# One kernel, all five engines' instruction lists put in another order

## The chip, the cores and the metric

One core of a Trainium2 chip (trn2). The metric is the device time of one execution in microseconds. The kernel before was timed three times; the median is 172.73 us (172.65 to 173.1 us). A profile is one further execution, recorded by the hardware profiler.

## What is computed

One transformer block over eight batches `x[b]` of 128 rows by 256 columns in float32. The rows are heads times head dimension (8 heads of 16), the columns are both the queries and the keys, and key and value come from the same context tensor:

```python
x = x + cross_attention(layernorm(x), ctx, ctx, k_length)
x = x + mixture_ffn(layernorm(x), w_router, w_fc, w_proj)
```

The attention scores of batch b are scaled by a constant times the logarithm of `k_length[b]`, then softmax over the 256 keys. The FFN has two experts of 1024 hidden units, the activation is the square of a leaky ReLU with slope 0.5, and each row takes the one expert that the router prefers, times its softmax weight.

## The kernel before

Five engines run lists of their own, written out by hand: SyncE (`@block.sync`, line 211) issues most transfers, GpSimd (`@block.gpsimd`, called POOL in the profile), ScalarE (`@block.scalar`, ACT), VectorE (`@block.vector`, DVE) and TensorE (`@block.tensor`, PE). Each list begins behind small functions, one per step, and each function first waits for the semaphores of the data it reads and of the buffers that it overwrites. An engine works its list strictly in order: an entry that waits holds all that stand behind it. No planner runs in the kernel; the order of the calls is all there is.

To keep float32 precision at the speed of the rounded float32 format, operands are split into a rounded part (`_hi`, made by ScalarE) and a remainder (`_lo`, made by VectorE or POOL), and products are made in three parts.

**Attention, one batch b after the other.** `load_x` and `load_kv` bring x and the context. VectorE makes mean and variance (`x_moments`, three stages), ScalarE `x_ln` and `x_rstd`, VectorE a Newton step in two stages (`x_newton`) and `q_normalise`; then `q_part_hi` on ScalarE and `q_part_lo` on VectorE. `stack_q` and `stack_k` copy the parts, by transfers on SyncE's queue, into `q_st` and `k_st`. For batch 0 alone TensorE does this for q (`q_permute`, with selectors that POOL fills from the constants in `fill_sel`; the results are put in place by ScalarE's and VectorE's `q_put`). TensorE makes the scores in four parts g (`scores_qk`, line 1265), VectorE takes a row maximum of each (`row_max`, line 813, from PSUM), splits the four (`split_max_hi`, line 826, and `split_max_lo`, line 831), TensorE transposes them (`max_transpose`, line 1301), ScalarE copies them out (`max_rows`, lines 503 and 506). With the maxima subtracted inside the product, TensorE makes the scores the other way round (`scores_kq`, line 1318), ScalarE takes the exponential of each (`exp`, line 514), TensorE multiplies with the values (`values`, line 1342, in two halves). From batch 4 on the maxima are put into `q_st` by a transfer (`stack_max`, with `stack_pick` and `clear_max` as its preparation). VectorE then turns and divides (`pv_turn`, `den_inverse`, `attention_out`, `attention_turn`) and adds x (`x2_sum`, with x loaded once more by `keep`).

**FFN, in four groups g of two batches.** A second layer norm (`x2_moments`, `y_ln`, `y_rstd`, `x2_newton`, `x2_normalise`), TensorE's `x_transpose`, its parts (`xt_part_hi`, `xt_part_lo`), and then sixteen chunks: `ffn1` (line 1358, six matmuls), for each two chunks `leaky` and `square_hi` on ScalarE, `square` on POOL and `square_lo` on VectorE (line 921), and `ffn2` (line 1388, six matmuls). `expert_out` weighs the result into `y`; `router`, `neg_logit`, `neg_abs`, `coef_exp`, `coef_sum`, `top_weight` and `coefs` make the weights; `store` writes. The weights come in eight pieces each (`load_weights(w, n)`), are rounded by ScalarE (`split_w`), and their remainders are made by POOL for the first product and by VectorE (`split_w_lo`) for the second.

TensorE's list also holds 50 calls `warm(k)` and two `fill(n)`, which multiply a block of zeros into a scratch bank; the scheme needs no result of them. Each call is recorded as two matmuls.

Of the waits, the steps use these most:

```python
def keep(b):
    wait(sp, s_x2, b - 1)
...
def y_ln(b):
    act.wait_ge(s_yvar, b + 1)
...
def max_rows(b):
    j = b % 2
    act.wait_ge(s_mt, b + 1)
...
def stack_max(q, b):
...
    q.wait_ge(s_mrows, b + 1)
...
```

So `keep(b)` waits for `x2_sum(b - 2)`, `y_ln(b)` for `x2_moments(b, 2)`, `max_rows(b)` for `max_transpose(b)` and `stack_max(b)` for `max_rows(b)`.

Of the kernel before, what the change touches and what calls it, by code (L numbers as in the profile page):

```python
# [25 lines left out]
def build(nc, x, ctx_kv, ctx_t, w_router, w_fc_t, w_proj_t, consts, out):  # L26
# [3 lines left out]
    with ExitStack() as stack:  # L30
# [181 lines left out]
        def _(sp):  # L212
# [25 lines left out]
            load_v(0)  # L238
            stack_k(sp, 1, 0)
            stack_k(sp, 1, 1)  # L240
            stack_q(sp, 1, 0)
            stack_q(sp, 1, 1)
            load_x(sp, 3)
            stack_k(sp, 1, 2)
            stack_q(sp, 1, 2)
            load_weights(sp, 0, 1)
            keep(0)
            load_weights(sp, 0, 2)
            load_weights(sp, 0, 3)
            load_x(sp, 4)  # L250
            load_weights(sp, 0, 4)
            load_weights(sp, 0, 5)
            load_weights(sp, 0, 6)
            load_kv(sp, 3)
            load_x(sp, 5)
            stack_q(sp, 2, 0)
            stack_k(sp, 2, 0)
            stack_q(sp, 2, 1)
            stack_k(sp, 2, 1)
            stack_k(sp, 2, 2)  # L260
            stack_q(sp, 2, 2)
            load_v(1)
            load_v(2)
            load_weights(sp, 0, 7)
            load_x(sp, 6)
            keep(1)
            load_weights(sp, 1, 0)
            stack_k(sp, 3, 0)
            load_v(3)
            stack_q(sp, 3, 0)  # L270
            stack_k(sp, 3, 1)
            stack_k(sp, 3, 2)
            stack_q(sp, 3, 1)
            stack_q(sp, 3, 2)
            load_weights(sp, 1, 1)
            load_kv(sp, 4)
            load_weights(sp, 1, 2)
            load_kv(sp, 5)
            keep(2)
            load_weights(sp, 1, 3)  # L280
            load_x(sp, 7)
            load_weights(sp, 1, 4)
            stack_pick(sp, 0)
            stack_q(sp, 4, 0)
            stack_k(sp, 4, 0)
            stack_k(sp, 4, 1)
            stack_q(sp, 4, 1)
            stack_k(sp, 4, 2)
            stack_q(sp, 4, 2)
            load_weights(sp, 1, 5)  # L290
            load_kv(sp, 6)
            load_v(4)
            load_weights(sp, 1, 6)
            load_weights(sp, 1, 7)
            load_v(5)
            keep(3)
            stack_q(sp, 5, 0)
            stack_k(sp, 5, 0)
            stack_k(sp, 5, 1)
            stack_k(sp, 5, 2)  # L300
            stack_q(sp, 5, 1)
            stack_max(sp, 4)
            stack_pick(sp, 1)
            stack_q(sp, 5, 2)
            load_kv(sp, 7)
            load_v(6)
            load_v(7)
            stack_q(sp, 6, 0)
            stack_k(sp, 6, 0)
            stack_k(sp, 6, 1)  # L310
            clear_max(sp, 6)
            stack_q(sp, 6, 1)
            stack_max(sp, 5)
# [1393 lines left out]
```

## Time and profile before

| | us |
|---|---|
| median of three runs | 172.73 |
| lowest and highest | 172.65, 173.1 |
| span of the profiled execution | 170.4 |
| TensorE busy | 161.4 (95%) |
| VectorE busy | 129.2 (76%) |
| ScalarE busy | 97.0 (57%) |
| POOL busy | 58.6 (34%) |

The span runs from the first to the last instruction of the profiled execution; the times of the runs also hold what lies around it. A matmul's recorded length includes its way through the array, so that the next one of a row of matmuls starts earlier than the one before it ends; the price of a unit is read from starts. The granted TensorE clock is 0.999 of full over the span. The chain that ended last lies on TensorE for 75% of the span and on VectorE for 11%.

### The profile page before, as it was taken

How to read it: one execution, taken by the hardware profiler on the slowest of the kernel's cores; microseconds unless marked ns; L12 is line 12 of the kernel's file. 1: busy time of each engine (PE TensorE's matmuls, PEld its weight loads, DVE VectorE, ACT ScalarE, POOL GpSimd, SP SyncE). 2: the span in 40 equal slices, each digit the busy share in tenths (PEclk: the TensorE clock that was granted, in tenths of full speed). 3: DMA queues.
4: the chain of work that ended last, by engine and by line, in shares of the span. 5: the costliest groups of instructions: out<-in, count | busy, mean ns of one | idle time of the engine just before them, and what ended most of it. 6: DMA issues, size and time to landing. Idle time of an engine off the chain costs nothing.

```text
span 170.4 us, 4075 instructions
## 1 busy us (share of the span) xinstructions
PE 161.4 (95%) x1494; PEld 139.9 (82%) x1494; DVE 129.2 (76%) x301; ACT 97.0 (57%) x181; POOL 58.6 (34%) x68
## 2 busy tenths in 40 slices
PE   7998887899999989999989999999999999999992
PEld 7986745487698869896978798969879999999991
DVE  7799987999898999995999867953179875056442
ACT  4444979558659956957346526943794065335220
POOL 7331544630322420372521260405023253136330
PEclk9999999999999999999999999999999999999999
DMA  4577857794468054004501460002010000010001
GB/s 120 167 241 246 259 190 233 217 292 126 143 229 251 3 161 120 14 19 139 174 0 62 125 189 4 0 0 67 0 62 0 4 0 0 4 61 0 0 4 62
DMA packets 18883, 16.98 MB, mean 100 GB/s; under 512 B 1776, under 2 KB 18672, under 8 KB 18864
## 3 DMA queue, kind: packets, MB, share of 16 engines
q1 hardware_dynamic: 18144, 16.00, 30.3%
q10 hardware_dynamic: 720, 0.73, 1.5%
q8 instruction: 12, 0.20, 0.5%
q14 instruction: 7, 0.06, 0.1%
HBM read 8.72 MB, written 1.05 MB: 57 GB/s over the span
## 4 chain that ended last, share of the span: by engine, by line
PE 75%; DVE 11%; issue 4%; SPq 3%; ACT 3%; DMA 2%; DVEq 0%; ACTq 0%
PE hp L1358 25%; PE ops L1388 22%; PE pv L1342 6%; PE stp L1318 6%; PE ops L1273 5%; DVE negm L813 5%; PE snp L1265 3%; DMA x_raw<-x 2%; ACT probs L514 2%; DVE a_lo L921 2%; PE ops L1376 2%; PE pv L1376 1%; PE stp L1324 1%; PE pv L1398 1%; PE snp L1301 1%
## 5 line engine op out<-in xcount | busy, mean ns | idle before, releaser
L378 POOL TENSOR_TENSOR a_buf<-l_buf 128x512 f32<-128x512 f32 x32 | 35.7, 1119 | 77.8 <-DVE a_lo L921 44.6
L514 ACT ACTIVATE probs<-stp,scale_b 128x1024 f32<-128x1024 f32 x30 | 33.4, 1114 | 14.8 <-PE stp L1318 11.3
L1358 PE MATMUL hp<-xt_hi,wfc_hi 128*128 128x256 f32 x128 | 37.2, 291 | 0.0
L813 DVE TENSOR_REDUCE negm<-snp 128x4 f32<-128x1024 f32 x28 | 34.1, 1218 | 3.6 <-PE snp L1265 3.4
L1358 PE MATMUL hp<-xt_hi,wfc_lo 128*128 128x256 f32 x128 | 35.8, 279 | 0.0
L1358 PE MATMUL hp<-xt_lo,wfc_hi 128*128 128x256 f32 x128 | 35.7, 279 | 0.0
L522 ACT ACTIVATE l_buf<-hp 128x512 f32<-128x512 f32 x32 | 18.8, 594 | 23.7 <-PE hp L1358 17.0
L921 DVE TENSOR_TENSOR a_lo<-a_buf,a_hi 128x512 fp32r<-128x512 f32 x32 | 26.2, 831 | 7.6 <-ACT a_hi L529 6.2
L1358 PEld LDWEIGHTS hp<-xt_hi,wfc_hi 128*128 128x128 f32 x128 | 24.0, 188 | 2.1 <-issue 1.0
L1388 PE MATMUL ops<-wproj_hi,a_hi 128*128 128x256 f32 x112 | 23.6, 292 | 0.5 <-DVE wproj_lo L953 0.5
L1358 PEld LDWEIGHTS hp<-xt_hi,wfc_lo 128*128 128x128 f32 x128 | 24.1, 188 | 0.0
L1358 PEld LDWEIGHTS hp<-xt_lo,wfc_hi 128*128 128x128 f32 x128 | 24.1, 188 | 0.0
L1388 PE MATMUL ops<-wproj_hi,a_lo 128*128 128x256 f32 x112 | 22.3, 281 | 0.0
L1388 PE MATMUL ops<-wproj_lo,a_hi 128*128 128x256 f32 x112 | 22.3, 281 | 0.0
L529 ACT ACTIVATE a_hi<-l_buf 128x512 fp32r<-128x512 f32 x32 | 19.7, 625 | 2.2 <-PE ops L1388 2.1
L1388 PEld LDWEIGHTS ops<-wproj_hi,a_hi 128*128 128x128 f32 x112 | 17.1, 188 | 2.1 <-issue 1.1
L1273 PE MATMUL ops<-blank 128*128 128x128 f32 x100 | 17.0, 321 | 1.1 <-DVE blank L808 1.1
L1388 PEld LDWEIGHTS ops<-wproj_hi,a_lo 128*128 128x128 f32 x112 | 17.2, 188 | 0.0
L1388 PEld LDWEIGHTS ops<-wproj_lo,a_hi 128*128 128x128 f32 x112 | 17.2, 188 | 0.0
L1318 PE MATMUL stp<-q_st,k_st 64*128 64x256 f32 x120 | 16.1, 319 | 1.0 <-ACT probs L514 0.8
L1273 PEld LDWEIGHTS ops<-blank 128*128 128x128 f32 x100 | 14.7, 224 | 2.7 <-DVE blank L808 1.1
L1342 PE MATMUL pv<-probs,v_one 128*32 128x256 f32 x256 | 16.8, 385 | 0.0
(112 smaller groups left out, 237.2 us busy)
## 6 DMA issues: line engine op xcount, KB each, us to landing
k_st<-k_hi SPq DMA_DIRECT2D x16, 128.0 KB, 2.1
wfc_raw<-w_fc_t SPq DMA_DIRECT2D x8, 256.0 KB, 4.4
wproj_raw<-w_proj_t SPq DMA_DIRECT2D x8, 256.0 KB, 3.5
q_st<-q_hi SPq DMA_DIRECT2D x14, 128.0 KB, 2.1
x_raw<-x SPq DMA_DIRECT2D x8, 128.0 KB, 3.0
k_st<-k_lo SPq DMA_DIRECT2D x8, 128.0 KB, 2.4
v_raw<-ctx_t SPq DMA_DIRECT2D x8, 128.0 KB, 2.6
x_keep<-x SPq DMA_DIRECT2D x8, 128.0 KB, 2.7
```

The source lines that it names most:

```text
L378: pool.tensor_tensor(a_buf[d % 2][:, :, :], l_buf[d % 2][:, :, :], l_buf[d % 2][:, :, :], ALU.mult).then_inc(s_a, 1)
L514: act.activation(probs[g][:, :, :, :], pair[:, :, :].rearrange("p e (c n) -> p e c n", c=KC), ACT.Exp, scale=scale_b[:, b:b + 1]).then_inc ...
L522: act.activation(l_buf[d % 2][:, :, :], hp[:, d % 2, :].rearrange("p (c n) -> p c n", c=2), ACT.Prelu, alpha=0.5).then_inc(s_l, 1)
L529: act.activation(a_hi[d % NA][:, :, :], l_buf[d % 2][:, :, :], ACT.Square).then_inc(s_ahi, 1)
L813: dve.tensor_reduce(negm[b % 2][:, :, :, g].rearrange("p c e -> p e c"), pair[:, :, :].rearrange("p e (c n) -> p e c n", c=KC), AX.X, ALU. ...
L921: dve.tensor_tensor(a_lo[d % NA][:, :, :], a_buf[d % 2][:, :, :], a_hi[d % NA][:, :, :].bitcast(f32), ALU.subtract).then_inc(s_alo, 1)
L1265: last = pe.matmul(pair[:, e, qc * KEYS:(qc + 1) * KEYS], q_st[j][rows, g, qc * P:(qc + 1) * P], k_st[j][rows, g, :], start=(qc == 0), sto ...
L1273: pe.matmul(ops_[:, 0:P], blank[:, :], blank[:, :], start=True, stop=True, skip_group_check=True)
L1318: last = pe.matmul(pair[:, e, kc * DIM:(kc + 1) * DIM], k_st[j][rows, g, kc * P:(kc + 1) * P], q_st[j][rows, g, :], start=(kc == 0), stop= ...
L1342: last = pe.matmul(pv[32 * g:32 * g + 32, e * DIM:(e + 1) * DIM], v_one[j][:, kc * HEADS + h, :], probs[h // 2][:, h % 2, kc, :], start=(e ...
L1358: last = pe.matmul(hp[:, d % 2, half], wfc[w][:, kc, c * P:(c + 1) * P], xt[:, kc, :], start=(c % 2 == 0 and kc == 0 and w == 0 and xt is ...
L1388: last = pe.matmul(ops_[:, t * DIM:(t + 1) * DIM], a[d % NA][:, c % 2, t * P:(t + 1) * P], wproj[w][:, c, :], start=(c % CH == 0 and part ...
```

## The change

The calls of all five lists are put in another order. None is added or dropped, no function is changed, and the load of ScalarE's activation table stays first in its list. Each engine's results are used in the same way; only what stands ahead of what differs. The parts that the prediction speaks of:

```diff
 # SyncE
             load_x(sp, 0)
             load_x(sp, 1)
+            load_weights(sp, 0, 0)
+            load_weights(sp, 0, 1)
+            load_weights(sp, 0, 2)
             stack_k(sp, 0, 0)
             stack_k(sp, 0, 1)
             stack_k(sp, 0, 2)
+            keep(1)
+            load_kv(sp, 2)
+            keep(0)
             load_x(sp, 2)
-            load_kv(sp, 2)
-            load_weights(sp, 0, 0)
...
             load_v(2)
+            load_v(3)
+            keep(2)
             load_x(sp, 6)
...
+            stack_max(sp, 4)
+            load_v(5)
             load_weights(sp, 1, 6)
             load_weights(sp, 1, 7)
...
 # GpSimd
+            place_v(5)
+            split_k(6)
             square(0, 4)
             square(0, 5)
...
 # ScalarE
+            load_consts()
             load_kv(act, 0)
-            load_consts()
-            load_kv(act, 1)
             k_part_hi(0)
             x_ln(0)
             x_rstd(0)
+            pick_rows()
+            split_w(0, 0)
             q_part_hi(0)
+            len_log()
             x_ln(1)
             x_rstd(1)
+            load_kv(act, 1)
+            q_put()
...
             x_ln(2)
+            x_ln(3)
             x_rstd(2)
+            x_rstd(3)
             exp(0, 0)
...
+            leaky(0, 5)
+            y_ln(2)
+            y_rstd(2)
             x_ln(7)
+            k_part_hi(6)
+            coef_exp(0)
+            max_rows(4)
+            y_ln(3)
+            y_rstd(3)
+            exp(4, 0)
...
 # VectorE
             x_moments(0, 0)
+            len_float()
             x_moments(0, 1)
...
             row_max(0, 0)
-            q_part_lo(1)
             row_max(0, 1)
             row_max(0, 2)
             row_max(0, 3)
+            x_moments(2, 0)
             split_max_hi(0)
+            x_moments(2, 1)
             split_max_lo(0)
-            x_moments(2, 0)
-            x_moments(2, 1)
+            q_part_lo(1)
...
+            row_max(1, 3)
+            split_max_hi(1)
             x_moments(4, 0)
-            row_max(1, 3)
             x_moments(4, 1)
-            split_max_hi(1)
-            q_part_lo(2)
+            x_moments(4, 2)
+            x_moments(5, 0)
             split_max_lo(1)
...
             row_max(2, 1)
-            x2_moments(0, 1)
             x_moments(6, 0)
...
             row_max(2, 2)
...
+            row_max(3, 3)
+            split_max_hi(3)
+            split_max_lo(3)
             x_newton(5, 0)
...
+            neg_logit(3)
+            neg_abs(3)
+            coef_sum(3)
+            xt_part_lo(3)
             square_lo(2, 4)
...
 # TensorE
             q_permute(0)
+            q_permute(1)
+            scores_qk(0, 0)
+            scores_qk(0, 1)
             warm(12)
-            q_permute(1)
...
             values(0, 0)
             values(0, 1)
+            warm(35)
+            warm(36)
             max_transpose(1)
+            warm(37)
+            warm(38)
+            warm(39)
             scores_kq(1, 0)
...
             warm(45)
             warm(46)
             warm(47)
+            fill(2)
+            warm(48)
+            warm(49)
+            max_transpose(2)
             scores_kq(2, 0)
...
             values(2, 0)
+            ffn1(0, 0)
+            max_transpose(3)
+            ffn1(0, 1)
             values(2, 1)
+            scores_kq(3, 0)
...
+            scores_qk(5, 0)
+            scores_kq(4, 0)
+            ffn2(0, 4)
+            x_transpose(1)
...
```

## Rows read from the trace of the kernel before

**Rows 1.** Windows: stretch, its length, busy us (instructions) by engine, PEclk, DMA share, GB/s.
```profile
80.00:90.00 10.00, 9.33 (x89) 8.19 (x82) 9.08 (x15) 4.32 (x8) 4.17 (x4) 1.00 0.31 85
...
110.00:120.00 10.00, 10.00 (x102) 8.24 (x101) 4.60 (x10) 4.61 (x8) 3.23 (x4) 1.00 0.11 29
```

**Rows 2.** Chain of waits that ended last, in order of time: start us, us, what.
```profile
99.46 0.70 PE hp L1358 x6
100.16 2.13 PE ops L1388 x18
...
103.00 0.44 PE snp L1265 x4
103.43 0.24 PE stp L1318 x4
...
112.37 2.05 PE pv L1342 x32
```

**Rows 3.** Timeline, 0 to 10 us: start us, us, engine line op, out<-in [idle <-releaser].
```profile
0.74 1.31 SPq L153 DMA_DIRECT2D x_raw<-x  x2
...
1.47 0.85 ACTq L451 DMA_DIRECT2D cst<-consts  x1
...
3.25 0.43 DVE L744 BATCH_NORM_STATS2 xst<-x_raw 128x6 f32<-128x256 f32 x1
...
5.04 0.41 DVE L775 TENSOR_SCALAR q_f<-x_raw,xmv,xsc 128x256 f32<-128x256 f32 x1
...
5.22 0.51 POOL L351 CAST a_hi<-cst 128x256 fp32r<-128x256 f32 x1 [1.41 <-DMA cst<-consts]
...
5.49 0.42 ACT L476 ACTIVATE q_hi<-q_f 128x256 fp32r<-128x256 f32 x1 [0.93 <-DVE q_f L775]
...
8.07 0.50 PE L1265 MATMUL snp<-k_st,q_st 64*128 64x256 f32 x4
```

**Rows 4.** Timeline, 10 to 20 us, ScalarE.
```profile
10.96 0.61 ACT L546 ACTIVATE pick<-cst 128x512 fp32r<-128x512 f32 x1
...
15.80 1.11 ACT L514 ACTIVATE probs<-stp,scale_b 128x1024 f32<-128x1024 f32 x1 [0.57 <-PE stp L1324]
```

**Rows 5.** Landing of the first FFN's weight pieces, from the tile's view.
```profile
DMA to landing us min/median/max: 2.8/4.4/4.8
```

**Rows 6.** Landing of the eight kv loads, from the tile's view.
```profile
DMA to landing us min/median/max: 2.6/2.9/4.6
```

**Rows 7.** Timeline, 20 to 32 us.
```profile
24.83 0.39 PE L1318 MATMUL hp<-q_st,k_st 64*128 64x256 f32 x2 [0.57 <-ACT mx L503]
...
27.28 0.59 SPq L153 DMA_DIRECT2D x_raw<-x  x1
...
31.36 0.43 DVE L744 BATCH_NORM_STATS2 xst<-x_raw 128x6 f32<-128x256 f32 x1 [0.33 <-DMA x_raw<-x]
```

**Rows 8.** Timeline, 32 to 45 us.
```profile
33.60 2.05 PE L1273 MATMUL ops<-blank 128*128 128x128 f32 x16
...
37.40 1.11 ACT L514 ACTIVATE probs<-stp,scale_b 128x1024 f32<-128x1024 f32 x1
```

**Rows 9.** Timeline, 45 to 60 us.
```profile
48.69 0.17 DVE L831 TENSOR_TENSOR nm_r<-negm,nm_r 128x16 fp32r<-128x16 f32 x1
...
50.40 0.39 PE L1318 MATMUL stp<-q_st,k_st 64*128 64x256 f32 x2
```

**Rows 10.** Timeline, 60 to 75 us.
```profile
62.28 0.66 SPq L206 DMA_DIRECT2D q_st<-mx  x1
...
67.06 0.40 PE L1318 MATMUL stp<-q_st,k_st 64*128 64x256 f32 x4
```

**Rows 11.** Timeline, 75 to 90 us.
```profile
79.43 0.39 PE L1301 MATMUL snp<-cst,nm_r 128*32 128x128 f32 x2
...
86.47 0.47 PE L1388 MATMUL ops<-wproj_hi,a_hi 128*128 128x256 f32 x2 [0.54 <-DVE wproj_lo L953]
...
88.60 0.40 PE L1318 MATMUL stp<-q_st,k_st 64*128 64x256 f32 x4
```

More of the change, by code:

```diff
@@ L608, in _ @@
             exp(2, 1)
+            k_part_hi(4)
+            exp(2, 2)
             xt_part_hi(0)
+            k_part_hi(5)
+            q_part_hi(4)
+            split_w(0, 7)
             split_w(1, 0)
-            x_rstd(6)
-            exp(2, 2)
-            k_part_hi(4)
+            split_w(1, 1)
             exp(2, 3)
+            split_w(1, 2)
+            max_rows(3)
             leaky(0, 0)
             square_hi(0, 0)
-            q_part_hi(5)
-            leaky(0, 1)
-            split_w(1, 1)
@@ new lines, in _ @@
+            den_inverse(2)
+            router(0)
+            router(1)
+            attention_out(2)
+            row_max(4, 0)
+            q_normalise(5)
+            split_w_lo(1, 2)
+            attention_turn(2)
+            row_max(4, 1)
+            square_lo(0, 0)
+            square_lo(0, 1)
+            row_max(4, 2)
+            x2_sum(2)
+            x2_moments(2, 0)
+            q_part_lo(5)
+            neg_logit(0)
+            pv_turn(3)
+            x2_moments(2, 1)
+            den_inverse(3)
@@ L1102, in _ @@
+            x_moments(7, 1)
+            x_newton(6, 1)
+            x_moments(7, 2)
             x2_sum(3)
+            x2_moments(2, 2)
             x2_moments(3, 0)
@@ L1147, in _ @@
+            row_max(6, 3)
+            x2_sum(4)
+            x2_moments(4, 0)
+            neg_logit(1)
+            split_max_hi(6)
+            x2_moments(4, 1)
             neg_abs(1)
-            row_max(6, 3)
-            split_max_hi(6)
+            x2_moments(4, 2)
             split_max_lo(6)
+            q_part_lo(7)
+            pv_turn(5)
             coef_sum(1)
-            pv_turn(5)
-            top_weight(1)
-            x2_moments(4, 1)
-            coefs(1)
             den_inverse(5)
-            x2_moments(4, 2)
@@ L1557, in _ @@
-            ffn2(0, 14)
             ffn2(0, 15)
+            ffn1(1, 5)
             scores_qk(6, 1)
             scores_kq(5, 1)
+            values(4, 1)
+            ffn1(1, 6)
+            scores_kq(5, 2)
+            scores_qk(6, 2)
             ffn1(1, 7)
             ffn1(1, 8)
-            scores_kq(5, 2)
-            scores_qk(6, 2)
             ffn2(1, 0)
+            scores_qk(6, 3)
+            scores_kq(5, 3)
+            values(5, 0)
+            ffn2(1, 1)
             ffn1(1, 9)
-            scores_kq(5, 3)
@@ L1568, in _ @@
-            scores_qk(6, 3)
-            values(5, 0)
             values(5, 1)
             max_transpose(6)
+            ffn2(1, 2)
             ffn1(1, 10)
-            ffn2(1, 1)
-            ffn2(1, 2)
+            ffn1(1, 11)
+            ffn1(1, 12)
+            ffn1(1, 13)
             ffn2(1, 3)
             ffn2(1, 4)
-            ffn1(1, 11)
+            scores_qk(7, 0)
+            scores_kq(6, 0)
             ffn2(1, 5)
```

685 lines of the change are left out of this document (301 added, 384 removed).

## The prediction

> **What bounds the kernel now.** I read the windows table first, for TensorE's busy time by stage. From 80 us on TensorE is nearly full and from 110 us on it is full [rows 1]; 80 to 90 us is the last stretch with a visible hole. Then the chain of waits: its last 78 us are TensorE instructions one behind the other, and they give the prices of the units of work [rows 2]: 0.70 us for one hidden chunk of the first FFN product (`ffn1`), 2.13 us for three of the second (`ffn2`, 0.71 each), 2.05 us for one batch of `values`, 0.67 us for a `scores_qk` and a `scores_kq` together. All engines keep the same entries, so TensorE's own work is the same before and after. The end moves only by what TensorE loses while it waits or runs `warm` fillers, and by when that work can begin. The waits lie in the first half, where attention is a ladder: scores, four maxima on VectorE, transpose, second scores, four exponentials, values. So I followed the ladder in the new order through the timelines, with the durations of the trace, and compared the two orders at points of equal TensorE work. A delay that is left when the hole at 80 to 90 us has been passed goes into the end one for one, since nothing is idle behind it.
>
> **The start.** Before, VectorE has the first batch's q at 5.04 us, ScalarE rounds it at 5.49 us, and the first scores run at 8.07 us [rows 3]. Three edits work on this. (a) ScalarE issues the constants before kv(0), and `len_float`, which needs them, stands ahead of `x_moments(0, 1)`. Before, the constants were issued at 1.47 us behind kv(0) and used by POOL at 5.22 us, 3.7 us later, for which POOL waited [rows 3]; as the first issue I let them land like the first x did, 2.5 us after its issue (0.74 to 3.25 us), so `len_float` costs its own 0.2 us, and up to 1.0 us if they again need 3.7. (b) ScalarE must now round `pick` and the first weight piece before `q_part_hi(0)`: 0.61 us for `pick`, and as much for the weight piece, which has the same 128x512 elements [rows 4]. It can begin them after `x_rstd(0)`, at about 5.0 us. The weight is now issued third on SyncE's queue, at about 2.05 us where the two x issues end, and a weight lands 2.8 to 4.8 us after its issue [rows 5]: 4.9 to 6.9 us. At the early end q is rounded at 6.2 us (+0.7), at the late end at 7.5 us (+2.0); I take 6.5 us (+1.0), since this piece is issued with little ahead of it. (c) The three weights stand ahead of the stacking of k(0), and kv(0) is issued 0.7 us later. A kv lands 2.6 to 4.6 us after its issue [rows 6], so by 4.1 to 6.1 us; I take 4.2, the short end, as x and kv had it at the start. The moved fillers cost nothing here: `warm(12)` no longer parts the two permutes, which gives some 0.2 us back, and `warm(18)` to `warm(27)` are over before the maxima are. First scores then at about 8.9 us: **+0.8 us**.
>
> **Batch 0 to 2.** `q_part_lo(1)` leaves the row of maxima (0.4 us back), while two moments of x(2) go between `split_max_hi(0)` and `split_max_lo(0)` or ahead of them, and `exp(0, 0)` waits for both x(3) logarithms: first exponential at 16.6 us, where it was 15.80 [rows 4], +0.8. In batch 1 the lower half of the maximum is put behind moments of x(4) and x(5), two of which take 0.43 us each, and TensorE has `warm(35)` and `warm(36)` ahead of `max_transpose(1)` and three more behind it. Its transpose comes after `values(0, 1)` in both orders, so the fillers lie on the path: first scores of batch 1 against k at 26.4 us, where they were at 24.83 [rows 7], +1.6. In batch 2 some of it comes back, since VectorE needs 1.2 us for each of four maxima anyway, and the six `warm` and the `fill(2)` ahead of `max_transpose(2)`, 16 matmuls, cost about what 16 cost before, 2.05 us [rows 8], and end when the maxima end. On the way lies a new wait: `keep(2)` stands on SyncE's queue ahead of `load_x(6)`, and waits for `x2_sum(0)` at about 28 us. x(5), issued at 27.28 us, was used at 31.36 us, 4.1 us later [rows 7], and VectorE waited 0.33 us for it; x(6), issued at about 28.8 us, comes at 31.8 to 32.9 us, with `x_moments(6, 0)` in front of `row_max(2, 2)`: nothing to 0.6 us. First exponential of batch 2 at 38.5 us, before 37.40 [rows 8]: **+1.1 us**.
>
> **Batch 3 and the first FFN.** Here the new order gains. `split_max_lo(3)` follows its maxima at once, and the weight splits and the router stand behind it: 46.3 us instead of 48.69. TensorE's `scores_kq(3, 0)` comes at 48.6 us instead of 50.40 [rows 9]. But by then TensorE has done two chunks of `ffn1`, where it had done six, and one of `ffn2`; four chunks and one, 3.5 us of work, are still owed. Net **+1.7 us**. Next is batch 4. On ScalarE `max_rows(4)` now stands behind `y_ln(2)`, `x_ln(7)`, `k_part_hi(6)` and `coef_exp(0)`. `y_ln(2)` needs `x2_moments(2, 2)`, which VectorE reaches only after `x2_sum(3)`, some 64.5 us. So the row of maxima is written at 65.6 us; before, SyncE could send it at 62.28 us [rows 10]. Behind it wait `exp(4, 0)` on ScalarE, and on SyncE `load_v(5)` and two weight pieces behind `stack_max(4)`. POOL, with `place_v(5)` ahead of `split_k(6)` and `square(0, 4)`, stands until v(5) is there, at about 69 us; TensorE wants that square only at 78 us. `scores_kq(4, 0)` comes 2.7 us or more after the sending, at about 68.8 us, before 67.06 [rows 10]. Both have then done 20 FFN chunks: **+1.7 us**, of which TensorE stands 0.8 us visibly.
>
> **The hole at 80 to 90 us.** At `max_transpose(5)` both orders have done 31 chunks and half of `values(4)`: 79.43 us before [rows 11], 80.9 after, +1.5. From there to the end of `scores_kq(5, 1)`, at 89.0 us (88.60 + 0.40), the old order spends 9.6 us on 8.4 us of work (six `ffn2` and two `ffn1` chunks, half of `values`, two pairs of scores and a transpose of some 0.3 us): it waits 0.54 us for `wproj_lo`, and the rest goes in smaller gaps [rows 11]. In the new order the last weight splits are done a little before TensorE asks, and the scores of batch 6 are launched some 1.4 us earlier. I let it win back 0.7 of the 1.2 us, not all, because its VectorE margins there are only 0.6 to 0.8 us. **+0.8 us** is left.
>
> **The tail** is full in both orders. `xt_part_lo(3)` now waits behind `coef_sum(3)`, and so for ScalarE's `coef_exp(3)`; three chunks of `ffn2` [rows 2] hide it nearly to the end, and if they don't, 0 to 0.5 us. I take 0. The last entries are those of before. Sum: 170.4 + 0.8 = 171.2 us of span. The profiled execution's span lies 2.3 us below the median of 172.73 us; with the same lead and end, **173.5 us**.
>
> **A rule against the start.** The constants' 3.7 us against the 2.5 us of x(0) [rows 3] show transfers of two queues delaying each other. The Trainium skill, DMA: Bandwidth & Descriptors, section Issuing engines are not separate DMA queues, says that transfers issued by SyncE and ScalarE run on the same engines and interleave. By that rule kv(0) shares with 768 KB of weights, and the case below that puts it at the long end would be the sum; the trace agrees as far as the constants go, and shows no kv beside three weights.
>
> **The rivals.**
> - *Parity* (0.20): the tight margins at 80 to 90 us hold and all 1.2 us come back, and the start costs 0.5 less. 0.8 − 0.5 − 0.5 is about 0: 172.5 us. For it: no TensorE wait is visible behind 88.60 us [rows 11].
> - *The earlier ladder wins* (0.30), the case on the other side. One mechanism: batch 3's maximum is turned 2.4 us sooner [rows 9], and all later batches stay ahead of the FFN, so TensorE never stands between 50 and 88 us. It decides if `max_rows(4)` comes no later than about 63.5 us, so that `scores_kq(4, 0)` is not waited for. Then 0.8 us visible wait and the 0.5 us left in the hole go, and 0.8 − 0.8 − 0.5 − 0.7 of smaller gaps gives 171.5 us. Against it: `y_ln(2)` stands in front.
> - *Late transfers* (0.17): kv(0) or the weight at its long end [rows 5, 6] gives 1.0 us more at the start, and x(6) 0.6 us: 175.1 us. For it: three weights, two x and the constants in flight together; against: short landings at the start before.
> - My forecast (0.33): 173.5 us, from 173.3 to 174.5.
>
> **How the numbers follow.** Slower is forecast plus late transfers, 0.50; within 0.3% (0.52 us, about what a measurement of this kernel tells from no change) is parity, 0.20; faster 0.30. The likeliest single time is 173.5 us. The range takes in the middle of the faster case and the late transfers with 0.5 us of tail: 171.3 to 175.7 us. The forecast's own range is 173.3 to 174.5 us.
>
> **What would show it.** Right: the first scores near 8.9 us; q's rounding waiting for `pick` and the weight piece; `scores_kq(1, 0)` near 26.4 us; `scores_kq(3, 0)` earlier than 50.40 us with two `ffn1` chunks done; a TensorE wait for the row of maxima near 68 us; no wait for `wproj_lo`. Wrong: first scores within 0.3 us of 8.07, or `max_rows(4)` before 63.5 us, would take the delay away; waits of TensorE behind 90 us would mean that VectorE or ScalarE has become the bound in the tail, which I price at nothing.

## The result, and the profile after

The changed kernel takes 178.73 us (median of 4 runs, 176.79 to 180.37), the kernel before 172.91 us beside it: a ratio of 1.030, 95% interval 1.024 to 1.036. (Medians are of all executions; ratios and intervals leave out the slow ones, which lie over 1.5% above the fastest of the same kernel.) Forecast were 173.5 us and at most 175.7. The profiled execution, the fastest of the four, took 176.79 us with a span of 175.0 us, 4.6 us more than the 170.4 of before. The runs of the new order also lie further apart than those of the old one, so in what follows differences under about 1 us between the times of two new orders are not read.

The windows of the changed kernel come first (the columns are those of [rows 1]): three of 2 us from 8 us on, then four of 10 us.

```profile
8.00:10.00 2.00, 1.45 (x12) 1.28 (x14) 1.73 (x6) 1.30 (x3) 0.00 (x0) 0.89 0.84 272
10.00:12.00 2.00, 2.00 (x14) 1.78 (x13) 1.59 (x2) 0.90 (x3) 0.00 (x0) 0.50 0.78 244
12.00:14.00 2.00, 2.00 (x17) 1.75 (x16) 0.89 (x2) 1.02 (x3) 1.73 (x4) 0.76 1.04 339
...
40.00:50.00 10.00, 8.42 (x77) 6.19 (x74) 8.52 (x21) 7.71 (x14) 1.47 (x2) 0.83 0.46 136
...
80.00:90.00 10.00, 9.58 (x83) 8.96 (x84) 8.62 (x19) 4.57 (x8) 3.14 (x3) 1.00 0.41 120
90.00:100.00 10.00, 10.00 (x105) 7.84 (x108) 8.70 (x20) 6.81 (x12) 3.32 (x4) 1.00 0.05 15
...
110.00:120.00 10.00, 10.00 (x97) 8.61 (x96) 7.46 (x16) 5.12 (x7) 3.40 (x4) 1.00 0.01 2
```

From 90 us on TensorE is full, as before [rows 1], so the loss is made ahead of that and kept. And there is something that the trace of before does not have: a granted clock of 0.50, which is TensorE's lower level of 1.2 GHz, in 10 to 12 us, and 0.83 on average from 40 to 50 us.

Then the timeline of the changed kernel, all engines, at the points that the forecast used:

```profile
2.08 1.68 SPq L168 DMA_DIRECT2D wfc_raw<-w_fc_t  x3
...
6.78 0.63 ACT L542 ACTIVATE wfc_hi<-wfc_raw 128x512 fp32r<-128x512 f32 x1 [1.47 <-DMA wfc_raw<-w_fc_t]
...
7.32 0.40 ACT L476 ACTIVATE q_hi<-q_f 128x256 fp32r<-128x256 f32 x1
...
7.86 0.71 PE L1283 MATMUL stp<-q_hi,a_hi 128*128 128x256 f32 x4 [1.45 <-ACT q_hi L476]
...
9.58 0.79 PE L1265 MATMUL snp<-k_st,q_st 64*128 64x256 f32 x4 [0.55 <-DMA k_st<-k_hi]
...
10.73 2.66 PE L1273 MATMUL ops<-blank 128*128 128x128 f32 x12
...
18.65 1.11 ACT L514 ACTIVATE probs<-stp,scale_b 128x1024 f32<-128x1024 f32 x1 [0.19 <-PE stp L1324]
...
20.15 0.50 PE L1265 MATMUL snp<-k_st,q_st 64*128 64x256 f32 x4 [0.96 <-DMA q_st<-q_lo]
...
28.89 0.39 PE L1318 MATMUL hp<-q_st,k_st 64*128 64x256 f32 x2
...
40.35 1.11 ACT L514 ACTIVATE probs<-stp,scale_b 128x1024 f32<-128x1024 f32 x1 [0.50 <-PE stp L1324]
...
68.51 0.36 ACT L506 ACTIVATE mx<-snp 32x256 fp32r<-32x256 f32 x1
...
84.17 0.38 PE L1301 MATMUL snp<-cst,nm_r 128*32 128x128 f32 x2
```

The rounding of q stands behind the weight piece, which lands 4.7 us after its issue, and runs at 7.32 us instead of 5.49 [rows 3]. TensorE stands still for 1.45 us, the scores come at 9.58 us instead of 8.07, and at half clock: 0.79 us where 0.50 was [rows 3]. The first exponential is 2.85 us late [rows 4], the first scores of batch 1 against k 4.06 us (28.89 against 24.83 [rows 7]), the first exponential of batch 2 2.95 us [rows 8]. `max_transpose(5)`, with 31 FFN chunks done in both kernels, comes 4.7 us late [rows 11], and that is the difference of the spans (4.6 us).

The chain of waits says which kind of thing it is. Of the kernel before it holds 2% transfers, of the changed one 8%. The chain of before has one transfer, x(6) (start us, us from issue to landing, tile):

```profile
27.28 4.06 DMA x_raw<-x
```

These are the changed kernel's, behind the load of the first x:

```profile
5.74 3.70 DMA k_st<-k_hi
...
17.21 2.90 DMA q_st<-q_lo
...
28.55 2.23 DMA q_st<-q_lo
...
85.58 3.31 DMA q_st<-mx
```

Now the ladder waits for the last stack of k(0), then of q(1), then of q(2). These are small. The stack of k(0) is issued in time (5.74 us, before 5.33) and lands late. The other two are issued late as well: that of q(1) at 17.21 us, that of q(2) at 28.55 us (before 24.99). SyncE's row of the kernel before for q(1):

```profile
12.41 0.55 SPq L185 DMA_DIRECT2D q_st<-q_lo  x1
```

So 4.8 us of q(1)'s delay are made ahead of its transfer, by the late maxima and by VectorE's list, which has `q_part_lo(1)` behind them. How long the landings take, the list of transfers from 0 to 24 us shows (tile, queue, number, KB each, median us from issue to landing). The kernel before:

```profile
DMA packets 5465, 4.93 MB, mean 205 GB/s; under 512 B 485, under 2 KB 5464, under 8 KB 5464
...
x_raw<-x SPq DMA_DIRECT2D x6, 128.0 KB, 3.0
k_st<-k_hi SPq DMA_DIRECT2D x5, 128.0 KB, 2.1
q_st<-q_hi SPq DMA_DIRECT2D x4, 128.0 KB, 2.1
```

The changed kernel:

```profile
DMA packets 5492, 4.95 MB, mean 206 GB/s; under 512 B 488, under 2 KB 5363, under 8 KB 5491
...
x_raw<-x SPq DMA_DIRECT2D x6, 128.0 KB, 3.8
k_st<-k_hi SPq DMA_DIRECT2D x4, 128.0 KB, 3.3
...
wr<-w_router ACTq DMA_DIRECT2D x1, 256.0 KB, 4.0
...
q_st<-q_hi SPq DMA_DIRECT2D x2, 128.0 KB, 3.7
```

The same 4.9 MB are moved in the same time. But by then the new order has issued the router's 256 KB, a keep, a v and one more weight piece, 768 KB in all, where the old one has issued four more stacks, and the stacks take longer from issue to landing: in the median 3.3 and 3.7 us for the two kinds shown, against 2.1, and 2.9 us for the stacks of `k_lo` and `q_lo`, against 2.5 and 2.1. The Trainium skill, DMA: Bandwidth & Descriptors, section Issuing engines are not separate DMA queues, has transfers that ScalarE, SyncE and GpSimd issue interleave on the same 16 engines. The traces agree: these longer landings, and in e14 below a load on ScalarE's queue that delays a stack on SyncE's.

### The profile page after: what moved, and what is told of

Its sections match the earlier page's. It is cut to its first block, busy times and chain, and to the rows that moved or that the text cites. A ratio compares the mean times of both kernels' runs of the same rounds, so it can differ in the third digit from the quotient of the medians.

```text
span 175.0 us, 4075 instructions
## 1 busy us (share of the span) xinstructions
PE 164.1 (94%) x1494; PEld 142.6 (81%) x1494; DVE 129.7 (74%) x301; ACT 97.5 (56%) x181; POOL 58.4 (33%) x68
## 4 chain that ended last, share of the span: by engine, by line
PE 74%; DMA 8%; DVE 8%; issue 4%; ACT 3%; SPq 2%; DVEq 0%
PE hp L1358 25%; PE ops L1388 20%; PE pv L1342 7%; PE stp L1318 6%; PE snp L1265 5%; DMA q_st<-q_lo 3%; PE ops L1273 3%; DVE negm L813 2%; DMA k_st<-k_hi 2%; ACT probs L514 2%; DMA q_st<-mx 2%; PE stp L1324 2%; PE ops L1376 2%; DMA x_raw<-x 1%; PE pv L1376 1%
## 5 line engine op out<-in xcount | busy, mean ns | idle before, releaser
L921 DVE TENSOR_TENSOR a_lo<-a_buf,a_hi 128x512 fp32r<-128x512 f32 x32 | 23.4, 754 | 6.3 <-POOL a_buf L378 4.1
L1273 PE MATMUL ops<-blank 128*128 128x128 f32 x100 | 17.5, 333 | 1.1 <-DVE blank L808 1.1
L1318 PE MATMUL stp<-q_st,k_st 64*128 64x256 f32 x120 | 16.6, 325 | 1.8 <-ACT probs L514 0.7
L1273 PEld LDWEIGHTS ops<-blank 128*128 128x128 f32 x100 | 15.5, 239 | 2.5 <-DVE blank L808 1.1
```

The lines of the kernel that those rows point to most:

```text
L921: dve.tensor_tensor(a_lo[d % NA][:, :, :], a_buf[d % 2][:, :, :], a_hi[d % NA][:, :, :].bitcast(f32), ALU.subtract).then_inc(s_alo, 1)
L1273: pe.matmul(ops_[:, 0:P], blank[:, :], blank[:, :], start=True, stop=True, skip_group_check=True)
L1318: last = pe.matmul(pair[:, e, kc * DIM:(kc + 1) * DIM], k_st[j][rows, g, kc * P:(kc + 1) * P], q_st[j][rows, g, :], start=(kc == 0), stop= ...
```

## The experiments

Two theories stood at first. **Clock**: TensorE's idle stretch lowers its clock, and what then runs at half speed is the loss. **Ladder**: what stands ahead of what in batches 0 to 2 makes it. Later ones are named in the expectations: **A**, the start is what costs; **B**, batches 1 to 3 of the new order lose as much by themselves; **C**, a row of loads that come late; **D**, the order of the compute instructions itself.

### The start, and fillers for the clock

Start taken back in the new order (e1), and the same edits alone in the old order (e4):

```
 e1: SyncE              e1: ScalarE
-load_weights 0,0..0,2  +q_part_hi(0)
 stack_k(0, 0..2)        pick_rows()
+load_weights 0,0..0,2   split_w(0, 0)
                        -q_part_hi(0)
 e4: SyncE               e4: ScalarE
 load_x(1)              +pick_rows()
+load_weights 0,0..0,2  +split_w(0, 0)
 stack_k(0, 0)           q_part_hi(0)
```

> The changed order with the start's two edits taken back alone: SyncE issues its three weight pieces behind the stacks of k(0), ScalarE rounds q(0) ahead of pick and the first weight piece. Clock theory (TensorE stands still for 1.45 us, its clock falls to the lower level, and what follows runs at half speed): q rounded near 5.8 us, first scores near 8.4 us, no stretch of 2 us under 0.95 of the clock before 30 us, the second scores of batch 0 near 10.9 us where they were at 13.3, first exponential near 16.3 us; about 2 us less in all, 174.3 to 175.3 us where the changed kernel's profiled run had 176.8. Ladder theory (the loss is made by what stands ahead of what in batches 1 and 2, q's lower part above all): only the 1.2 us of the first scores come back or less, kq(1,0) stays behind 27.5 us, 175.6 to 176.8 us.

> The kernel before with the start's two edits alone: three weight pieces first on SyncE's queue behind x(0) and x(1), pick and the first weight piece rounded ahead of q(0) on ScalarE. Clock theory: q rounded near 7 us, TensorE stands still for over 1 us, the clock falls to the lower level behind it, first scores near 9.5 us, and 2 to 3.5 us are lost, 175 to 176.4 us. Ladder theory: 1 to 1.4 us of later first scores go through to the end, 173.9 to 174.3 us, with no further loss. If the start is hidden by the later slack: 172.6 to 173.2 us.

e1: 180.11 us (1.041, 1.036 to 1.045), so it was no mending: in the trace, of its slowest execution (182.79 us), ScalarE's `split_w(0, 0)` still stood ahead of `q_put`, and the scores waited until 11.8 us. e4: 175.86 us (1.018, 1.015 to 1.022). Two rows of e4's timeline:

```profile
8.69 0.71 PE L1283 MATMUL stp<-q_hi,a_hi 128*128 128x256 f32 x4 [2.14 <-ACT q_hi L476]
...
10.55 0.50 PE L1265 MATMUL snp<-k_st,q_st 64*128 64x256 f32 x4
```

The maxima of batch 0 come 3.2 us late, and every exponential up to 96 us does so by 3.17 us, within 0.03: a delay of the start goes to the end one for one. The time is the one that the clock theory expected, but it came another way: in this execution the clock stayed at 1.00 through a pause of 2.14 us, so the price of 3.2 us is latency. (The other three executions had a mean clock of 0.99; no trace shows where it fell in them.)

Fillers where TensorE stood, in the new order (e2 at the start, e3 also in batch 2):

```
 e2, e3: TensorE         e3: TensorE
 warm(11)               +fill(3)
+fill(12)                scores_qk(3, 0)
 q_permute(0)           +fill(2)
                         scores_kq(2, 1)
                        +fill(2)
                         scores_qk(3, 1)
                        +fill(3)
```

> The changed order with 12 more fillers of 128 columns ahead of the first permute of q, so that TensorE works from 6.4 to 7.9 us, where it stood still. Nothing else becomes earlier. Clock theory: first scores unchanged at 9.6 us, but at full clock, the clock stays above 0.95 from 8 to 14 us, the third scores of batch 0 near 11.7 us instead of 13.3, first exponential near 17.1 us instead of 18.65, and 1 to 1.6 us less at the end: 175.2 to 175.8 us. Ladder theory: the clock's fall lies beside VectorE's maxima and q's lower part and costs 0.4 us or less: 176.4 us or more.

> The fillers of the last run and ten more in batch 2 (three ahead of the first scores of batch 3, two behind them, two behind the second scores_kq of batch 2, three behind the second scores of batch 3), where TensorE was busy 1.29 of 2 us before its clock fell the second time. Clock theory: no stretch of 2 us under 0.95 anywhere, the first transpose of x2 near 0.66 us instead of 1.12, and both falls' price back, 2.3 to 3 us: 173.8 to 174.5 us. Ladder theory: within 0.5 us of the last run.

e2: 177.90 us (1.031, 1.027 to 1.035). The clock was 1.00 from 8 to 14 us, and the first exponential came at 17.47 us, 1.2 us earlier: that is what the first fall costs there. At the first maxima of batch 4 nothing of it was left (55.86 us, changed kernel 55.83). e3: 179.54 us (1.036, 1.028 to 1.043); its profiled execution had a mean clock of 0.999 and took 177.66 us. The fillers themselves lay on the path in batch 2, so e3 does not price the second fall, but it shows that the full clock does not bring the old time. Nor does it without such fillers: one execution of e5 and one of e17, both below, had a mean clock of 1.00 and took 176.93 and 176.26 us. The clock theory falls as the cause of the whole.

Start taken back whole (e5): as e1, and on ScalarE

```
 q_put()
 load_router()
+pick_rows()
 pick_keys()
+split_w(0, 0)
```

> The changed order with the start taken back whole: as in the first of these runs, and pick and the first weight piece also stand behind ScalarE's put of q(0) into the stack, which they held until 11.8 us there. Theory A (the start's delay goes one for one to the end): first scores at 8.1 to 8.5 us, first exponential 15.8 to 16.4 us, the time 3 us below the changed kernel's, 174 to 175 us against 177.7 to 179. Theory B (batches 1 and 2 of the new order set the pace, by stacks of q and k on SyncE and by moments ahead of maxima, and take back what the start gives): the first exponential as in A, but the first of batch 2 still at 39.5 us or later and the time 176.5 us or more.

177.40 us (1.025, 1.020 to 1.030). The fourth maximum of batch 0 ran 0.37 us *earlier* than before, and then VectorE stood for x(2). Its rows:

```profile
11.98 1.22 DVE L813 TENSOR_REDUCE negm<-hp 128x4 f32<-128x1024 f32 x1
15.07 0.43 DVE L744 BATCH_NORM_STATS2 xst<-x_raw 128x6 f32<-128x256 f32 x1 [1.87 <-DMA x_raw<-x]
```

`x_moments(2, 0)` stands ahead of the split of the maxima in the new order, and x(2) was issued at 9.96 us (before 5.94) and landed 5.1 us later. The first exponential was at 19.02 us, no better than the changed kernel's. Theory B's time and its late batch 2 (first exponential at 40.36 us) held, its early first exponential did not: a second late load lay right behind the first.

### Where in the order the loss is made

Before's order on every engine up to a batch's transposed maxima, the new order behind it (e6 from batch 1, e7 from batch 2, e8 from batch 3):

```
 each engine's list:
+ before's entries up to max_transpose(k), max_rows(k), split_max_lo(k),
  on SyncE up to stack_q(k + 1, 2)
+ all remaining entries, in the new order      k = 1, 2, 3
```

> The order of before on every engine up to batch 1's transposed maxima (about 24.5 us), the new order for all entries behind them. Theory A (the start is what costs): 172.5 to 173.3 us. Theory B (batches 1 to 3 of the new order lose as much by themselves): 174 to 176 us, with the loss made by the first exponential of batch 3.

> The order of before up to batch 2's transposed maxima (about 36 us), the new order behind them. Theory A: 172.5 us, within 0.5. Theory B, if the loss is made in batches 2 and 3 (ScalarE's exponential of batch 2 behind weight pieces, the first FFN later): 173.5 to 175 us; if in batch 1: 172.5 us, and the run before is slower than this one.

> The order of before up to batch 3's transposed maxima (about 49.5 us), the new order behind them. Theory A and theory B: 172.5 us, within 0.5. Third theory (the later order gains what the forecast's faster case had): 171 to 172 us. Fourth (the late row of maxima of batch 4, behind y_ln(2), costs what the forecast had): 173.2 us or more.

e6: 177.40 us (1.025, 1.019 to 1.031), above what either theory had; e7: 174.24 us (1.008, 1.005 to 1.012); e8: 175.59 us (1.016, 1.010 to 1.022). Rows of e7 (ScalarE's rows of maxima of batch 3 and 4, TensorE's `scores_kq(4, 0)`):

```profile
47.61 0.39 ACT L503 ACTIVATE mx<-snp 128x256 fp32r<-128x256 f32 x1
...
65.85 0.36 ACT L506 ACTIVATE mx<-snp 32x256 fp32r<-32x256 f32 x1
...
69.22 0.40 PE L1318 MATMUL stp<-q_st,k_st 64*128 64x256 f32 x4
```

With the front of before, the later order does what the forecast had for it: the row of maxima of batch 3 is 2.2 us earlier (49.80 before), that of batch 4 is written at 65.85 us (forecast 65.6), and `scores_kq(4, 0)` comes at 69.22 us, +2.2 (forecast +1.7); nothing is won back from 80 to 90 us. That is 1.4 us of the whole loss by the ratio (0.9 to 2.0). The larger part, about 3 us, is made ahead of it, and e6 says how. Its order is the old one up to 24.5 us, its first exponential is 0.4 us late, and yet its first exponential of batch 2 comes at 40.26 us (before 37.40, changed kernel 40.35). So the new order between batch 1's and batch 2's transposed maxima loses about as much without the start as the changed kernel has lost there with it: the two do not add.

e8 is a mixture with a stall of its own (the old list had spent the FFN chunks with which the new one fills batch 3, and TensorE stood 1.21 us for exponentials). Its profiled execution, the slowest of its four (177.01 us), also lost 1.1 us in the part that is still in the old order, where a weight piece kept ScalarE 1.18 us ahead of batch 0's third exponential; the same list does not land alike in every execution. It settles nothing.

### One engine's list against the others

SyncE's list alone new in the old kernel (e9); in the new kernel SyncE's and ScalarE's front old (e10); in e6 SyncE's list old further on (e11) or the router's load late (e14):

```
 e9:  before, SyncE's list in the new order up to stack_q(3, 2)
 e10: changed, SyncE old up to stack_q(3, 2), ScalarE up to max_rows(0)
 e11: e6, SyncE old up to stack_q(3, 2)
 e14: e6, ScalarE
-load_router(), pick_keys()
 x_rstd(4)
...
 y_rstd(0)
+load_router(), pick_keys()
```

> The kernel before with SyncE's list alone in the new order up to the last stack of q(3) (about 38 us), all other engines as before. Theory C (the order of the transfers makes the loss: loads that nobody needs yet go ahead of the stacks and of x(2), which the ladder waits for): 175 to 177.5 us, with first scores about 1 us late, the stack of q(1) or x(2) late in batch 0 and the stack of q(2) landing later in batch 1. Theory D (the compute orders of ScalarE, VectorE and TensorE make it): within 0.7 us of 172.7.

> The changed kernel with SyncE's list up to the last stack of q(3) and ScalarE's list up to the first row of maxima in the order of before: all transfers of the first 34 us as they were, and q(0) rounded ahead of pick and the weight piece; VectorE, TensorE and GpSimd keep the new order. Theory C: first exponential 16 to 16.6 us, first of batch 2 at 37.4 to 38.5 us, 173.2 to 174.8 us. Theory D: 176 us or more, with the first of batch 2 at 39.5 us or later.

> The run that takes the new order from batch 1 on (177.4 us), with SyncE's list in the order of before up to the last stack of q(3). In that run the stack of q(2) landed 3.9 us after its issue, TensorE stood 1.82 us for it, and x(6) came 1.27 us late. Theory C: both go, the first exponential of batch 2 near 38.3 us instead of 40.26, and 174 to 175 us. Theory D, or if ScalarE's load of the router, 256 KB that stays ahead of these stacks, is what delays them: within 0.8 us of 177.4.

> The run with the new order from batch 1 on, with the load of the router and the keys' pick where they were before on ScalarE (behind y_rstd(0)); there 256 KB were issued at 24.74 us beside the stacks of q(2), which landed 3.9 us after the issue. If that load delays the stack: landing near 27.4 us, no wait of TensorE over 0.8 us there, first exponential of batch 2 near 38.3 us, and 174.3 to 175 us as in the run from batch 2 on. If not: 176.5 to 177.5 us again.

e9: 179.13 us (1.036, 1.030 to 1.042), above even theory C's range. **The order of the transfers alone costs as much as the whole change**, with all compute instructions in the old order. Its chain of waits has

```profile
5.41 5.14 DMA k_st<-k_hi
```

and the maxima of batch 0 are 2.6 us late. Only that part is a wait for a landing. At batch 2's first maximum the delay is 4.7 us, because VectorE's small instructions grew beside GpSimd's weight splits (rows in the last section). At batch 2's first exponential it is 6.5 us: TensorE had stood for VectorE, and behind this pause its granted clock was 0.50 from 34 to 38 us:

```profile
33.87 0.79 PE L1265 MATMUL snp<-k_st,q_st 64*128 64x256 f32 x4 [2.48 <-DVE negm L813]
```

These 6.5 us go to the end. e10: 184.09 us (1.062, 1.055 to 1.069), by an error of the mixture: `split_w(0, 1)` stood ahead of the first exponential and waited 3.09 us for a piece now loaded late; it decides nothing between C and D. e11: 176.36 us (1.017, 1.011 to 1.024), between the two expectations and 1.0 us under e6; the stack of q(2) was late there too, with 1.69 us of waiting, so the router's load beside it was the suspect. e14 shows that it was: TensorE's wait of e6 (1.82 us) is gone and the first maximum of batch 2 comes at 28.15 us (29.96 in e6, 27.89 before). Yet e14 took 178.56 us (1.031, 1.027 to 1.036), where 174.3 to 175 were expected: VectorE now met the next late load, x(6), issued at 30.53 us (before 27.28) behind `keep(2)`. Row of e14:

```profile
33.50 0.43 DVE L744 BATCH_NORM_STATS2 xst<-x_raw 128x6 f32<-128x256 f32 x1 [2.30 <-DMA x_raw<-x]
```

### Loads mended one after the other

e12: the loads of batches 0 and 1 and their users on ScalarE in the old order; e13: and `q_part_lo(1)` between the maxima.

```
 e12: changed, SyncE old up to stack_q(1, 2), ScalarE up to exp(0, 0)
      (load_consts() stays first)
 e13: e12, VectorE
 row_max(0, 0)
+q_part_lo(1)
...
 split_max_lo(0)
-q_part_lo(1)
```

> The changed kernel with what feeds batches 0 and 1 in the order of before, loads and their users together: SyncE's list up to the last stack of q(1), ScalarE's up to the first exponential (constants still first, so that VectorE's len_float does not wait). VectorE, TensorE, GpSimd and all that is behind stay new. Theory C (late transfers of batches 0 and 1, x(2) among them, make the loss of the front): row of maxima of batch 0 at 14.5 to 15 us, first exponential 15.7 to 16.4, first of batch 2 near 38.5 us, and 174 to 175 us: the forecast without its start, plus the work owed in batch 3. Theory D (VectorE's and TensorE's new order in batches 0 and 1): first exponential in time, but the first of batch 1 still behind 27.5 us and 176 us or more.

> The run before, with the lower part of q(1) back between the maxima of batch 0 on VectorE. In the changed kernel the first scores of batch 1 waited for its stack until 20.15 us (14.51 before) and the second scores_kq of batch 0 stood behind them. If that order costs by itself: first maximum of batch 1 near 16.3 us against 18 us or later, and 0.5 to 1 us less than the run before. If it lies beside the exponentials: the same time within 0.4 us.

e12: 180.77 us (1.042, 1.035 to 1.049), e13: 178.52 us (1.032, 1.026 to 1.037). Both fail by mixing: ScalarE's `pick_keys`, a weight piece and x(3)'s logarithm came behind the first exponential, and VectorE's new order wants x(3) ahead of batch 1's first maximum; it stood 3.05 us for its logarithm in e13. They tell nothing of theory C, nor of D.

e15 keeps ScalarE's new plan and brings x(2) and x(3) forward; e16 also x(6); e17 adds e13's edit:

```
 e15: e5, SyncE                     e16: e15, VectorE
 stack_k(0, 2)                      +q_normalise(4)
+load_x(2)                           attention_out(0)
 load_weights(0, 0)                 e16: SyncE
+load_kv(2), load_x(3)              +load_x(6)
 load_weights(0, 1)                  load_v(2), load_v(3), keep(2)
...                                 -load_x(6)
 stack_q(1, 2)                      e15: ScalarE
+load_weights(0, 2), keep(1), (0)    exp(0, 1)
                                    +load_router()
```

> The changed kernel with the start taken back as in the second of these runs, and on SyncE x(2) and x(3) ahead of all but one weight piece and ahead of both keeps; the router's load behind ScalarE's second exponential. In that second run VectorE stood 1.87 us for x(2) ahead of the split of the maxima. Theory C: that wait goes, the row of maxima of batch 0 is written at 14.5 to 15.3 us and the first exponential runs by 16.6; the next late load is x(6), so the row of maxima of batch 2 comes at 38.3 us or later and the time is 176 to 177.5 us. Theory D: the first exponential stays behind 17.5 us.

> The run before, with q_normalise(4) ahead of batch 0's last attention steps on VectorE, which frees the buffer of x(6), and the load of x(6) ahead of v(2), v(3) and the keep on SyncE. Theory C: x(6) is there before its moments, row of maxima of batch 2 at 36.8 to 37.8 us, first exponential of batch 2 by 39 us, and 174.3 to 175.3 us, the forecast with its work owed in batch 3 not won back. Theory D: 176 us or more.

> The run before, with the lower part of q(1) back between the maxima of batch 0. Theory C: the stack of q(1) lands some 3 us earlier, the first maximum of batch 1 comes at 16.5 us instead of 18 or later, and it gives 0 to 0.7 us more: 174 to 175 us.

e15: 177.97 us (1.032, 1.027 to 1.036). x(2)'s wait is gone and the first exponential is at 15.65 us, earlier than before; then, instead of x(6),

```profile
18.26 0.51 PE L1265 MATMUL snp<-k_st,q_st 64*128 64x256 f32 x4 [2.07 <-DMA q_st<-q_lo]
...
25.98 0.43 DVE L744 BATCH_NORM_STATS2 xst<-x_raw 128x6 f32<-128x256 f32 x1 [0.90 <-DMA x_raw<-x]
```

the stack of q(1) is late, and x(4), behind the first of these waits the granted clock is 0.50 from 20 to 22 us, and at batch 2's first maximum (31.32 us) e15 is where the changed kernel is (31.37). The forecast's 0.4 us *back* for `q_part_lo(1)` behind the maxima was a loss. e16: 178.83 us (1.034, 1.029 to 1.040), e17: 177.36 us (1.024, 1.017 to 1.031): neither gave what was expected. In e16 x(6) came in time, but v(2) came later than in e15, so GpSimd's weight splits did (until 39.60 us), and beside them `split_max_hi(2)` took 0.95 us, where e15 has 0.13:

```profile
38.69 0.95 DVE L826 CAST nm_r<-negm 128x16 fp32r<-128x16 f32 x1
```

Behind that the granted clock was 0.50 from 44 to 48 us. In e17 ScalarE's rounding of q(1) stood behind the weight piece and kept VectorE 1.27 us; TensorE stood 1.95 us for VectorE, its granted clock was 0.50 from 14 to 16 us, and the ten fillers ahead of batch 0's `max_transpose` took 4.13 us, past VectorE's maxima. The first exponential came at 18.94 us (15.91 in e16).

The last run mends all of these together (e18):

```
 e15, and SyncE                     ScalarE
 load_weights(0, 1)                  k_part_hi(0)
-load_v(1), load_weights(0, 3)      +load_kv(1)
 stack_q(1, 0) ... stack_q(1, 2)    ...
+load_weights(0, 3)                  k_part_hi(2)
 load_weights(0, 2), keep(1), (0)   +split_w(0, 0)
+load_v(1), load_x(4)               VectorE
 load_v(0)                           as e13
```

> The changed kernel with each late load of batches 0 and 1 that the runs so far showed brought forward together with its user: the start, x(2) and x(3) as in e15; q(1) not behind the first weight piece on ScalarE and its lower part between the maxima on VectorE; kv(1) behind ScalarE's first k part; the stacks of q(1) and k(1) ahead of v(1) and the later weight pieces, x(4) ahead of v(0) and weights. Orders of TensorE and GpSimd, and all else, stay new. Theory C (a row of late loads): no wait of TensorE over 1 us up to batch 1's second scores, clock 1.00 up to there, exponentials of batch 0 within 0.5 us of the kernel before, first exponential of batch 1 near 26.5 us and of batch 2 near 38.5 us, 174 to 175.3 us. Theory D (TensorE's and VectorE's new order with its fillers): the first exponential of batch 1 behind 28 us all the same, and 176 us or more.

177.17 us (1.023, 1.014 to 1.032). All four exponentials of batch 0 are within 0.40 us of the kernel before, batch 1's fourth maximum is 0.48 us earlier, the clock is 1.00 in each window of 2 us up to 60 us. And then three engines stand at once (timeline of e18: SyncE's issues, and who waits for them):

```profile
17.98 0.59 SPq L215 DMA_DIRECT2D v_raw<-ctx_t  x1
...
19.69 0.54 SPq L159 DMA_DIRECT2D kv_raw<-ctx_kv  x1
20.28 0.60 SPq L153 DMA_DIRECT2D x_raw<-x  x1
...
24.61 1.93 PE L1342 MATMUL pv<-probs,v_one 128*32 128x256 f32 x32 [2.60 <-POOL v_one L367]
...
25.77 0.42 ACT L470 ACTIVATE k_hi<-kv_raw 128x256 fp32r<-128x256 f32 x1 [2.60 <-DMA kv_raw<-ctx_kv]
...
26.14 0.43 DVE L744 BATCH_NORM_STATS2 xst<-x_raw 128x6 f32<-128x256 f32 x1 [2.57 <-DMA x_raw<-x]
```

v(0), kv(3) and x(5) come about 6 us after their issue, behind what was brought forward; from 20 to 26 us the DMA engines are busy 0.92 to 0.98 of the time (0.89, 0.50 and 0.63 in the three windows of before). The first exponential of batch 1 is 3.6 us late, and the 174 to 175.3 us of theory C are not reached. Theory D's numbers came out (29.18 us, and 176 us or more), but where the rows stop, they stop for loads. No version beats the kernel before.

**What follows.** Shown: the start's edits cost 3.2 us by themselves in the old order (e4); the new order of the transfers alone costs as much as the whole change, by a late stack, by VectorE's grown instructions and by the lower clock behind its pause (e9); in the new order, taking one late load away puts a wait on the next, x(2) (e5), q(1) and x(4) (e15), v(0), kv(3) and x(5) (e18), x(6) (e14), and the first exponential of batch 2 is 2.4 to 4.0 us late in all four; the lower clock follows such waits, adds to them, and is not needed for the loss (e3, e5, e17, e18). The order from batch 2 on, transfers included, adds about 1.4 us (e7). Argued, not shown: that the 768 KB which the old order keeps behind the first 24 us are what the first batches lack. A run that keeps just these back, with their users, was not made. Open: what the new compute orders of batches 0 and 1 would cost if their loads came in time. e10, e12 and e13 were meant to say it and stalled on loads that did not fit. Which load is late also depends on both orders, since the new VectorE list asks for x(2) ahead of the split of batch 0's maxima and sends q(1)'s stack behind them.

## Why the prediction was wrong

- **Direction**: right, slower at 0.50, but not by the terms of the sum. Late transfers, the case I gave 0.17, came nearest in its mechanism, but its price (1.0 and 0.6 us) was too small.
- **The start, +0.8 us**: this step failed. I took kv(0) and the weight near their short ends. kv(0) did land short (k's first part at 3.78 us, 2.6 us after its issue), so the rule that I set against the start did not show on it; but the weight came at the late end and the last stack of k(0), which I did not price at all, took 3.70 us from its issue. By e4 the start's edits are worth 3.2 us in the old order. In the changed kernel the scores were 1.5 us late, and TensorE's fall to 1.2 GHz behind its pause, which is not in the forecast, made it 2.85 us at the first exponential (1.2 us of it by e2).
- **Batches 0 to 2, +0.8, +1.6, +1.1 us**: this step failed too; measured +2.85, +4.06 and +2.95. Late loads were priced for x(6) alone, and in the changed kernel x(6) came without a wait; the wait behind `keep(2)` stood in e6 and e14 (1.27 and 2.30 us). The transfer at 27.28 us that I read as x(5) [rows 7] is the old order's x(6). SyncE's list was read for what stands ahead of what, not for how long each transfer takes and when what it sends is ready; `q_part_lo(1)` was counted by VectorE's 0.4 us, not by the stack behind it (issued at 17.21 us) nor by the `scores_kq(0, 1)` queued behind batch 1's first scores on TensorE.
- **Batch 3 and 4, +1.7 us**: right as a mechanism (e7: a row of maxima 2.2 us earlier, and +2.2 us at `scores_kq(4, 0)`). In the changed kernel the row of maxima of batch 4 came at 68.51 us (forecast 65.6). The visible wait of 0.8 us for it did not come: TensorE had the owed chunks to do.
- **80 to 90 us**: no wait for `wproj_lo`, as forecast, but the 0.7 us were not won back; a new wait for `stack_max(5)`, behind the last stack of q(6) on SyncE, stands there (0.42 us of TensorE). Of +1.5 us forecast at `max_transpose(5)`, +4.7 were measured, and they stayed.
- **The tail** costs nothing, as forecast: TensorE is full from 90 us on.

The mistake under all of these is the sum. I added small delays and took gains off them as if each were alone. Where every step waits for a load, the latest load counts, and a gain elsewhere is worth nothing until that load is mended.

## What to carry to other kernels

When a list of transfers is reordered, read the landing times of the small, urgent ones (here the stacks, 2.1 us) and ask what stands in flight with them, not only what stands ahead of them in the list; whether holding back bulk that is wanted late would help is the run that is missing here. A weight rounded early on one engine needs its load early on another, and so moves everything between. And before crediting a mended wait, look for the next load that would stop the same ladder: here there was one each time, worth 0.9 to 2.6 us of standing still. And a moved transfer also moves what its landing starts on other engines, as GpSimd's weight splits in e9 and e16.

## What the runs showed of the hardware

A pause of TensorE does not always lower its clock. In the changed kernel TensorE stood still for 1.45 us, worked for 1.2 us and stood 0.55 us more for the stack; behind that the granted clock was 0.50, its lower level of 1.2 GHz. Behind 2.14 us in e4's profiled execution it stayed at 1.00, and behind 2.48 us in e9 it fell to 0.50.

VectorE's small instructions can grow when GpSimd works. Rows of e9, VectorE and then GpSimd:

```profile
28.65 1.01 DVE L782 TENSOR_TENSOR q_lo<-q_f,q_hi 128x256 fp32r<-128x256 f32 x1
29.59 1.23 DVE L759 SCALAR_TENSOR_TENSOR xsc<-xn,xrs 128x1 f32<-128x1 f32 x1
...
31.18 1.49 DVE L863 TENSOR_TENSOR x<-x_keep,att 128x256 f32<-128x256 f32 x1
```

```profile
27.82 2.98 POOL L371 TENSOR_TENSOR wfc_lo<-wfc_raw,wfc_hi 128x512 fp32r<-128x512 f32 x2
31.02 1.38 POOL L371 TENSOR_TENSOR wfc_lo<-wfc_raw,wfc_hi 128x512 fp32r<-128x512 f32 x1 [0.21 <-ACT wfc_hi L542]
```

The same three take 0.43, 0.16 and 0.42 us in the changed kernel, and 0.38, 0.15 and 0.42 us in the kernel before, whose VectorE list e9 has. The second ends at 30.82 us as GpSimd's pair of weight splits does (30.80), the third at 32.67, behind the next split's end at 32.40, and 2.7 us are lost against the changed kernel (0.58, 1.07 and 1.07). The Trainium skill, SBUF — State Buffer, section SBUF: two separate sides, has VectorE and GpSimd take turns at a shared pair of ports, held for a whole instruction, where VectorE has two inputs in SBUF and GpSimd's instruction reads SBUF; the rows agree, the instructions being of that kind.
